# A rest of none to three tiles behind the rounds of four in a mixture-of-experts stage, in place of a rest of none or two

## The chip, the cores and the metric

One core of a Trainium2 chip runs the whole kernel in one launch. The metric is the time of the execution in microseconds (us), read as the median of several executions. The engines are TensorE (PE, with its weight loads as PEld), VectorE (DVE), ScalarE (ACT), GpSimd (POOL) and SyncE (SP), which here only issues transfers and waits. Each engine runs its own instruction stream, and they meet at semaphores.

## The reference, cut to what matters

Audio features of 64 clips by 125 frames by 64 numbers go through a context window of 5 frames, a linear layer, ReLU and a batch norm, then an attention block, then a mixture of experts. That leaves 64 x 121 = 7744 tokens of width 128. The last stage is where the change lies:

```python
# B,T,D -> 7744 tokens of 128; 4 groups of 4 experts = 16 experts, hidden width 512
tw = _routing_weights(xf, Wr, br, Wgate, bgate)   # [7744, 16]
#   the best group, and the second one if the best holds at most 0.9 of the softmax;
#   in each chosen group the best expert, and the second one by the same rule of 0.9
for e in range(16):
    h = silu(xf @ W1[e]) * (xf @ W3[e])
    out = out + tw[:, e:e + 1] * (h @ W2[e])
```

A token has one to four experts with a weight above zero. Which ones they are depends on the data, and so does the number of tokens of each expert.

## The kernel before, in words

**Routing.** The kernel computes only what the routing asks for. While the attention stage runs, each token's row is scattered into a table in HBM (`routed`), which has a region of its own for each expert. An expert's region is cut into tiles of 512 rows (`TILE`); the last tile of an expert is filled up with rows of padding.

**The list of tiles.** DVE makes a table of tiles in two steps. The first 12 (`EARLY_TILES`) are full tiles that are known after 48 of the 64 clips; `early_tiles` lists them. The others follow once all tokens are counted: `late_tiles` computes for each expert its count divided by 512, rounded up, less its tiles that are already in the first 12, and a running sum over the experts, `last_tile`. `more_tiles` turns the last number of this sum into two integers that all engines read: the tiles in whole rounds of four behind the first 16 (`SURE_TILES`), and the rest. Before the change it adds 1 and rounds down to an even number first (`whole(both, both, 2)`), so the total is rounded up to an even number and the rest is 0 or 2. A tile beyond the list is served as padding: its table entry points at a region of padding rows, and it costs the same work as any other.

**The loop over tiles.** `tiles` is called once by each of the five engines, with the engine's own `tile` and `finish`. It runs 16 tiles for certain, then loops over blocks and rounds of four tiles (L457 to L463) with a branch at each, which leave out the rounds beyond `rounds_end`; then come two branches, L464 for a rest of none and L466 for a rest of two. `finish` empties the software pipeline, in which an engine works on parts of several tiles at a time.

**One tile.** PE transposes the 512 rows (L933) and does for each of four chunks of the hidden width a gate and an up product (`scores_ps`, `pt_ps`) and, two chunks later, the down product (`o_ps` and `proj_ps` in turn), each as three matmuls L919 to L921 of high and low halves; then it transposes the result back (L949). ACT does silu (L1085) and rounds to the high halves (L1066, `hid_hi`); DVE multiplies (L1488), makes the low halves (L1453, `hid_lo`) and scales the output rows (`out_half`, L1477). POOL writes a marker (L753) once the rows of a tile are ready and issues four indirect transfers (L787) that scatter them to `planes` in HBM. SP loads weights (L546) and rows (L554) of a tile three tiles ahead.

**The end.** SP waits with `sp.wait_ge(added[k], landed)` (L618) for all scatters of all 12 output buffers, then loads the planes (L628), DVE adds them up in 16 pieces (L1520), and SP stores the result (L622). The number `landed` depends on `rounds_end` and `rest`.

Of the kernel before, what the change touches and what calls it, by code (L numbers as in the profile page):

```python
# [10 lines left out]
ALU = mybir.AluOpType  # L11
# [16 lines left out]
EXPERTS = GROUPS * PER_GROUP  # L28
# [18 lines left out]
SUB = TILE // P  # L47
# [3 lines left out]
ROWS = 4  # L51
# [3 lines left out]
SURE_TILES = -(-FEWEST_TILES // 2) * 2 // ROWS * ROWS  # L55
# [13 lines left out]
EARLY_TILES = 12  # L69
# [81 lines left out]
def audio_tower(nc, x_t, conv_w, col_params, row_params, rope_tab, attn_w, route_w, expert_w, out):  # L151
# [3 lines left out]
    with ExitStack() as ctx:  # L155
        def sb(name, shape, dt=F32):
            return ctx.enter_context(nc.sbuf_tensor(name, shape, dt))
# [99 lines left out]
        last_tile = sb("last_tile", [P, EXPERTS])  # L257
# [7 lines left out]
        more_tiles_i = sb("more_tiles_i", [P, 4], I32)  # L265
# [169 lines left out]
        def tiles(eng, tile, finish, late=None, unrolled=False):  # L435

            for t in range(EARLY_TILES if unrolled else ROWS):
                tile(t, t % ROWS)  # L440
            if not unrolled:
                with eng.Fori(1, EARLY_TILES // ROWS) as i:
                    for u in range(ROWS):
                        tile(i * ROWS + u, u)
            if late is not None:
                late()
            eng.wait_ge(table_ready, 2)
            if unrolled:
                for t in range(EARLY_TILES, SURE_TILES):
                    tile(t, t % ROWS)  # L450
            else:
                with eng.Fori(EARLY_TILES // ROWS, SURE_TILES // ROWS) as i:
                    for u in range(ROWS):
                        tile(i * ROWS + u, u)
            rounds_end = eng.value_load(more_tiles_i[0:1, 0:1], min_val=0, max_val=TILES - SURE_TILES) + SURE_TILES
            rest = eng.value_load(more_tiles_i[0:1, 1:2], min_val=0, max_val=2)
            with eng.Fori(0, ROUND_BLOCKS) as k:  # L457
                with eng.If(k * (BLOCK * ROWS) + SURE_TILES < rounds_end):
                    with eng.Fori(0, BLOCK) as j:
                        first = k * (BLOCK * ROWS) + j * ROWS + SURE_TILES  # L460
                        with eng.If(first < rounds_end):
                            for u in range(ROWS):
                                tile(first + u, u)  # L463
            with eng.If(rest < 1):  # L464
                finish(rounds_end, ROWS)
            with eng.If(0 < rest):  # L466
                for u in range(2):
                    tile(rounds_end + u, u)
                finish(rounds_end + 2, 2)
            return rounds_end, rest  # L470

        def since(t, first):
# [27 lines left out]
        def _(sp):  # L500
# [99 lines left out]
            def load_tile(t, u):  # L600
                if since(t, ROWS):
                    load_weights(t, u)
                    load_rows(t, u)
                if is_tile_no(t, SURE_TILES - 1):
                    sp.wait_ge(resid_out, 16 * (ROUTES + 1))
                    sp.dma_start(resid_flat, out_flat).then_inc(resid_in, 16)

            def late():
                sp.wait_ge(pads_in, 16 * EXPERTS)
                sp.wait_ge(scattered[1], 16 * SCATTERS * (ROUTES - EARLY_GROUPS))  # L610
            rounds_end, rest = tiles(sp, load_tile, lambda t, u: load_tile(t, u % ROWS), late, unrolled=True)
            for k in range(EARLY_TILES):
                landed = 16 * SUB
                if k < ROWS:
                    landed = (rounds_end - (EARLY_TILES - ROWS)) * (16 * SUB // ROWS)
                if k < 2:
                    landed = landed + rest * (16 * SUB // 2)
                sp.wait_ge(added[k], landed)  # L618

            def store_part(c):  # L620
# [15 lines left out]
        def _(pool):  # L636
# [158 lines left out]
            def finish(t, u):  # L795
                add_rows(t - 2, u - 2)
                add_rows(t - 1, u - 1)
            pool.wait_ge(table_ready, 1)
            tiles(pool, tile, finish, unrolled=True)

        @block.tensor
        def _(pe):
# [180 lines left out]
            def finish(t, u):  # L983
                down(t - 1, u - 1, HC - 2)
                down(t - 1, u - 1, HC - 1)
                y_transpose(t - 1)
            tiles(pe, tile, finish)

        @block.scalar
# [107 lines left out]
        def _(dve):  # L1097
# [266 lines left out]
            def table_step(ins):  # L1364
                linked[0] += 1
                ins.then_inc(table_link, 1)
                dve.wait_ge(table_link, linked[0])
# [62 lines left out]
            def whole(to, of, n):  # L1430

                shift, tmp = n.bit_length() - 1, more_tiles_i[:, 3:4]
                table_step(nc.vector.tensor_scalar(tmp, of, shift, None, ALU.logical_shift_right))
                table_step(nc.vector.tensor_scalar(to, tmp, shift, None, ALU.logical_shift_left))

            def more_tiles():

                in_rounds, in_rest, both = (more_tiles_i[:, i:i + 1] for i in range(3))
                table_step(nc.vector.tensor_scalar(both, last_tile[:, EXPERTS - 1:EXPERTS], float(EARLY_TILES + 1 - SURE_TILES), None, ALU.add))
                whole(both, both, 2)  # L1440
                whole(in_rounds, both, ROWS)
                table_step(nc.vector.tensor_tensor(in_rest, both, in_rounds, ALU.subtract))

# [26 lines left out]
            def out_half(t, u, half):  # L1470

                at = result_at(t, u)
                if half == 0:
                    dve.wait_ge(y_tok_done, t + 1)
                    dve.wait_ge(w_row_done, t + 1)
                for s in range(half * SUB // 2, (half + 1) * SUB // 2):
                    last = nc.vector.tensor_scalar(y_rows[:, at, s, :], y_tok_ps[:, s * P:(s + 1) * P],  # L1477
                                                   w_row[:, at, s, 0:1], None, ALU.mult)
                if half == 1:
                    last.then_inc(y_rows_ready, 1)  # L1480

            def tile(t, u):
                for c in range(HC):
                    dve.wait_ge(silu_done, t * HC + (c + 1))
                    dve.wait_ge(up_done, t * HC + (c + 1))
                    if since(t, 1) or c >= 2:
                        dve.wait_ge(hid_ready, t * HC + (c - 1))
                    nc.vector.tensor_tensor(hid[:, c % 2, :], silu[:, c % 2, :], up_ps[c % 2], ALU.mult).then_inc(hid_done, 1)  # L1488

                    if c == 0 and is_tile(t - 2):  # L1490
                        out_half(t - 2, u - 2, 1)
                    if c == 1:
                        weights(t, u)
                    if c == 2 and is_tile(t + 1):
                        x_rest(t + 1, u + 1)
                    if c == 3 and is_tile(t - 1):
                        out_half(t - 1, u - 1, 0)
                    hidden_lo(t, c)
                    if is_tile_no(t, 0) and c == 3:
                        late_tiles()  # L1500
                    if is_tile_no(t, 1) and c == 1:
                        read_spread(2, late_table_ps, EARLY_TILES, TABLE - EARLY_TILES)
                    if is_tile_no(t, 1) and c == 3:
                        more_tiles()
                        tables_of(2, EARLY_TILES, TABLE - EARLY_TILES)
# [3 lines left out]
            def finish(t, u):  # L1509
                out_half(t - 2, u - 2, 1)  # L1510
                out_half(t - 1, u - 1, 0)
                out_half(t - 1, u - 1, 1)
# [45 lines left out]
```

## Time and profile before

| what | value |
|---|---|
| median of 3 runs | 947.02 us |
| lowest and highest | 946.28 us, 948.98 us |
| the profiled execution's own time | 944.89 us |
| its span, first to last instruction | 943.1 us |
| mean granted TensorE clock | 0.914 of full speed |

The durations below come from the profiled execution, whose time lies 2.13 us under the median. Between its span and its time are 1.79 us in which no instruction is recorded.

### The profile page before, as it was taken

The page shows a single profiled execution, that of the slowest core. Times are in us where ns is not written, and L with a number is a line of the kernel's source. Part 1 is how long each engine was busy: PE and PEld are TensorE (multiplying, and loading weights), DVE is VectorE, ACT ScalarE, POOL GpSimd, SP SyncE. Part 2 cuts the span into 40 slices and gives each one's busy share as a digit, 9 for nine tenths or more (in the row PEclk, how much of TensorE's full clock was granted, in tenths as well). Part 3 has the DMA queues.
Part 4 walks back from the last instruction along what each step waited for, and adds up shares of the span by engine and source line. Part 5 has one row for each costly group of instructions (what it writes and reads, how often), then busy time and mean ns, then how long its engine had stood idle before and what let it go on. Part 6 is the DMA issues. An engine that isn't in the chain of part 4 may idle for free.

```text
span 943.1 us, 17696 instructions
## 1 busy us (share of the span) xinstructions
PE 746.1 (79%) x4744; PEld 560.0 (59%) x4744; DVE 749.0 (79%) x2169; ACT 590.7 (63%) x1510; POOL 546.9 (58%) x614
## 2 busy tenths in 40 slices
PE   6957888878787878888622899999999999998300
PEld 2325666666566656666521678888788888886200
DVE  0458898999999999999783688888788888887386
ACT  1337998979797989897501456666565666665200
POOL 2057655127777767877777777877444545453500
PEclk9978999999999999999855899999999999999755
DMA  9878754448332323232346998778767676663199
GB/s 219 349 318 320 267 194 181 177 148 279 103 87 60 88 57 85 65 98 62 82 131 236 365 327 275 248 271 357 295 205 261 208 258 220 240 237 144 58 425 392
DMA packets 59860, 197.81 MB, mean 210 GB/s; under 512 B 13331, under 2 KB 30284, under 8 KB 52620
## 3 DMA queue, kind: packets, MB, share of 16 engines
q1 hardware_dynamic: 42556, 166.25, 49.5%
q0 software_dynamic: 17232, 30.70, 10.6%
q8 instruction: 33, 0.54, 0.2%
q14 instruction: 39, 0.32, 0.1%
HBM read 111.64 MB, written 81.24 MB: 205 GB/s over the span
## 4 chain that ended last, share of the span: by engine, by line
PE 43%; DVE 25%; ACT 9%; DMA 7%; issue 7%; POOL 5%; SPq 1%; DVEq 0%; POOLq 0%; ACTq 0%
DVE row_low L1176 5%; DMA resid<-planes 4%; ACT probs L1020 4%; PE scores_ps L920 4%; PE pt_ps L920 4%; PE scores_ps L921 4%; PE scores_ps L919 4%; PE pt_ps L921 3%; POOL routed L769 3%; PE pt_ps L919 3%; PE proj_ps L812 2%; PE dve_ps L812 2%; ACT v_heads L1049 2%; PE o_ps L921 2%; PE act_ps L933 2%
## 5 line engine op out<-in xcount | busy, mean ns | idle before, releaser
L769 POOL DMA_INDIRECT routed<-rows_all,slots x256 | 266.7, 1042 | 81.7 <-issue 81.7
L787 POOL DMA_INDIRECT planes<-resid,out_ids x152 | 159.1, 1046 | 40.6 <-issue 35.8
L1066 ACT ACTIVATE hid_hi<-resid 128x512 fp32r<-128x512 f32 x152 | 96.2, 633 | 111.0 <-DVE resid L1488 111.0
L1020 ACT ACTIVATE probs<-scores_ps,row_low 121x121 f32<-121x121 f32 x512 | 137.9, 408 | 1.9 <-DVE row_low L1176 1.6
L1488 DVE TENSOR_TENSOR resid<-resid,pt_ps 128x512 f32<-128x512 f32 x152 | 104.4, 687 | 38.9 <-PE pt_ps L921 30.4
L1453 DVE TENSOR_TENSOR hid_lo<-resid,hid_hi 128x512 fp32r<-128x512 f32 x152 | 105.5, 694 | 21.2 <-ACT hid_hi L1066 17.5
L1085 ACT ACTIVATE resid<-scores_ps 128x512 f32<-128x512 f32 x152 | 90.8, 598 | 34.7 <-PE scores_ps L921 33.0
L1049 ACT ACTIVATE v_heads<-act_ps,bv_heads,head_mask 128x121 f32<-128x121 f32 x256 | 101.9, 573 | 0.0
L840 PE MATMUL scores_ps<-v_heads,q_cm 64*121 64x484 f32 x256 | 70.6, 622 | 25.4 <-ACT probs L1020 25.4
L1176 DVE TENSOR_REDUCE row_low<-scores_ps 121x8 f32<-121x968 f32 x64 | 74.1, 1158 | 5.1 <-PE scores_ps L840 4.6
L865 PE MATMUL pt_ps<-ident,probs 121*121 121x121 f32 x512 | 75.7, 294 | 0.0
L1028 ACT ACTIVATE probs_t<-pt_ps 121x484 f32<-121x484 f32 x128 | 71.7, 660 | 1.5 <-PE pt_ps L865 1.5
L865 PEld LDWEIGHTS pt_ps<-ident,probs 121*121 121x121 f32 x512 | 63.4, 197 | 12.8 <-issue 12.8
L919 PE MATMUL scores_ps<-x_hi,w_slot 128*128 128x512 f32 x152 | 67.2, 442 | 4.7 <-issue 2.8
L857 PE MATMUL o_ps<-probs_t,v_tok 121*32 121x121 f32 x1024 | 42.1, 283 | 36.3 <-DVE att L1169 36.3
L753 POOL TENSOR_TENSOR marker<-eps_t 128x1 f32<-128x1 f32 x38 | 9.1, 240 | 93.2 <-DVE resid L1477 92.9
L920 PE MATMUL scores_ps<-x_lo,w_slot 128*128 128x512 f32 x152 | 60.7, 399 | 0.0
L920 PE MATMUL pt_ps<-x_lo,w_slot 128*128 128x512 f32 x152 | 60.5, 398 | 0.0
L921 PE MATMUL scores_ps<-x_hi,w_slot 128*128 128x512 f32 x152 | 60.4, 397 | 0.0
L921 PE MATMUL pt_ps<-x_hi,w_slot 128*128 128x512 f32 x152 | 60.1, 396 | 0.0
L919 PE MATMUL pt_ps<-x_hi,w_slot 128*128 128x512 f32 x152 | 60.0, 395 | 0.0
L1014 ACT ACTIVATE o_sb<-o_ps 128x242 f32<-128x242 f32 x64 | 25.4, 397 | 47.1 <-PE o_ps L857 47.1
(220 smaller groups left out, 1927.0 us busy)
## 6 DMA issues: line engine op xcount, KB each, us to landing
w_slot<-halves_w SPq DMA_DIRECT2D x39, 1536.0 KB, 7.1
halves_w<-w_slot SPq DMA_DIRECT2D x14, 1536.0 KB, 6.0
rows_all<-routed SPq DMA_DIRECT2D x39, 328.0 KB, 6.8
planes<-zeros SPq DMA_DIRECT2D x12, 968.0 KB
w_raw<-expert_w SPq DMA_DIRECT2D x11, 768.0 KB, 8.4
conv_in<-planes SPq DMA_DIRECT2D x8, 968.0 KB, 13.4
resid<-planes SPq DMA_DIRECT2D x8, 968.0 KB, 18.4
routed<-pad_rows SPq DMA_DIRECT2D x16, 328.0 KB, 9.3
```

The source lines that it names most:

```text
L769: pool.indirect_dma_start(out=routed, out_offset=bass.IndirectOffsetOnAxis(ap=slots[:, g, i:i + 1], axis=0), in_=rows[:, g * R + i % R, :] ...
L787: pool.indirect_dma_start(out=planes, out_offset=bass.IndirectOffsetOnAxis(ap=out_ids[:, at, s:s + 1], axis=0), in_=y_rows[:, at, s, :], i ...
L865: mm = pe.transpose(pt_ps[0:SEQ, h // 4, (h % 4) * SEQ:(h % 4 + 1) * SEQ], probs[:, (u - 1) % 2, h, :], ident[0:SEQ, 0:SEQ])
L919: pe.matmul(ps, w_h, x_h, start=start, stop=False)
L920: pe.matmul(ps, w_h, x_l, start=False, stop=False)
L921: return pe.matmul(ps, w_l, x_h, start=False, stop=stop)
L1020: ex = nc.scalar.activation(probs[:, u % 2, h, :], scores_ps[0:SEQ, h // 4, (h % 4) * SEQ:(h % 4 + 1) * SEQ], ACT.Exp, bias=row_low[:, u % ...
L1049: cp = nc.scalar.activation(v_heads[:, u % 2, h, :], vT_ps, ACT.Identity, bias=bv_heads[:, h:h + 1], scale=head_mask[:, h:h + 1])
L1066: nc.scalar.activation(hid_hi[:, c, :], hid[:, c % 2, :], ACT.Copy).then_inc(hid_hi_done, 1)
L1176: nc.vector.tensor_reduce(row_low[:, p, :].rearrange("p (a h) -> p a h", a=2), scores_ps[0:SEQ, :, 0:4 * SEQ].rearrange("p a (h j) -> p a ...
L1453: nc.vector.tensor_tensor(hid_lo[:, c, :], hid[:, c % 2, :], hid_hi[:, c, :].bitcast(F32), ALU.subtract).then_inc(hid_ready, 1)
L1488: nc.vector.tensor_tensor(hid[:, c % 2, :], silu[:, c % 2, :], up_ps[c % 2], ALU.mult).then_inc(hid_done, 1)
```

## The change

`rest` may be 0 to 3. It is no longer rounded: `more_tiles` drops the added 1 and the rounding to an even number. In `tiles`, a rest of n tiles is run by n nested steps, each tile in a branch of its own, and behind each tile is a branch that runs `finish` if it was the last. SP's count of landed scatters of the buffers 0, 1 and 2 becomes one tile's worth (64) more for a buffer k where rest is more than k.

```diff
@@ tiles
-            rest = eng.value_load(more_tiles_i[0:1, 1:2], min_val=0, max_val=2)
+            rest = eng.value_load(more_tiles_i[0:1, 1:2], min_val=0, max_val=ROWS - 1)
...
             with eng.If(rest < 1):
                 finish(rounds_end, ROWS)
-            with eng.If(0 < rest):
-                for u in range(2):
+            for u in range(ROWS - 1):
+                with eng.If(u < rest):
                     tile(rounds_end + u, u)
-                finish(rounds_end + 2, 2)
+                    with eng.If(rest < u + 2):
+                        finish(rounds_end + u + 1, u + 1)
             return rounds_end, rest
@@ SyncE, behind the tiles
-                if k < 2:
-                    landed = landed + rest * (16 * SUB // 2)
+                if k < ROWS - 1:
+                    landed = landed + ((rest + (ROWS - 1 - k)) >> 2) * (16 * SUB)
                 sp.wait_ge(added[k], landed)
@@ VectorE, more_tiles
-                table_step(nc.vector.tensor_scalar(both, last_tile[:, EXPERTS - 1:EXPERTS], float(EARLY_TILES + 1 - SURE_TILES), None, ALU.add))
-                whole(both, both, 2)
+                table_step(nc.vector.tensor_scalar(both, last_tile[:, EXPERTS - 1:EXPERTS], float(EARLY_TILES - SURE_TILES), None, ALU.add))
                 whole(in_rounds, both, ROWS)
                 table_step(nc.vector.tensor_tensor(in_rest, both, in_rounds, ALU.subtract))
```

## Rows read from the trace of the kernel before

**Rows 1.** Busy time by stage: stretch, its length, engines' busy us (instructions), clock, DMA share, GB/s.

```profile
480.00:548.90 68.90, 34.27 (x133) 26.50 (x133) 41.60 (x135) 17.77 (x32) 53.80 (x55) 0.68 0.81 274
548.90:857.80 308.90, 307.63 (x1465) 248.07 (x1465) 258.33 (x533) 192.82 (x332) 182.61 (x201) 1.00 0.73 259
857.80:892.99 35.19, 21.07 (x98) 16.30 (x98) 18.31 (x42) 12.70 (x22) 17.23 (x20) 0.90 0.17 61
892.99:943.10 50.11, 0.00 (x0) 0.00 (x0) 34.80 (x16) 0.00 (x0) 0.00 (x0) 0.50 0.96 396
```

**Rows 2.** Page, groups of instructions: the four scatters of each tile.

```profile
L787 POOL DMA_INDIRECT planes<-resid,out_ids x152 | 159.1, 1046 | 40.6 <-issue 35.8
```

**Rows 3.** Timeline of PE, two tiles of a round and crossing to the rest; start, length, instruction.

```profile
841.23 0.60 PE L933 MATMUL act_ps<-ident,rows_all 128*128 128x128 f32 x4
850.45 0.60 PE L933 MATMUL act_ps<-ident,rows_all 128*128 128x128 f32 x4
...
860.55 0.47 PE L919 MATMUL scores_ps<-x_hi,w_slot 128*128 128x512 f32 x1 [2.80 <-issue]
...
862.71 0.60 PE L933 MATMUL act_ps<-ident,rows_all 128*128 128x128 f32 x4
...
872.00 0.60 PE L933 MATMUL act_ps<-ident,rows_all 128*128 128x128 f32 x4
```

**Rows 4.** Timeline of POOL: markers of the last four tiles, and the last scatter.

```profile
864.10 0.19 POOL L753 TENSOR_TENSOR marker<-eps_t 128x1 f32<-128x1 f32 x1 [7.18 <-DVE resid L1477]
...
872.96 0.19 POOL L753 TENSOR_TENSOR marker<-eps_t 128x1 f32<-128x1 f32 x1 [3.11 <-DVE resid L1477]
...
881.38 0.19 POOL L753 TENSOR_TENSOR marker<-eps_t 128x1 f32<-128x1 f32 x1 [2.92 <-DVE resid L1477]
...
886.52 0.20 POOL L753 TENSOR_TENSOR marker<-eps_t 128x1 f32<-128x1 f32 x1
```

**Rows 5.** The chain that ended last, 880 to 893 us: start, length, what.

```profile
880.08 0.04 DVE hid_lo L1453
...
880.69 0.61 DVE resid L1477 x2
...
890.70 2.23 DMA planes<-resid,out_ids
```

**Rows 6.** Waits, 878 us to the end: who for whom, total, times, longest.

```profile
DVE rows_all L1520 <- DMA conv_in<-planes: 14.6, 5, 13.5
...
ACT conv_in L1078 <- PE proj_ps L921: 1.8, 1, 1.8
...
PE proj_ps L919 <- DVE hid_lo L1453: 0.8, 1, 0.8
```

**Rows 7.** DVE's timeline in `more_tiles`, and PE's next wait.

```profile
542.52 0.15 DVE L1439 TENSOR_SCALAR more_tiles_i<-last_tile 128x1 int32<-128x1 f32 x1
542.70 0.15 DVE L1433 TENSOR_SCALAR more_tiles_i<-more_tiles_i 128x1 int32<-128x1 int32 x1
542.89 0.15 DVE L1434 TENSOR_SCALAR more_tiles_i<-more_tiles_i 128x1 int32<-128x1 int32 x1
...
548.86 0.66 PE L949 MATMUL dve_ps<-ident,conv_in 128*128 128x128 f32 x4 [1.05 <-ACT conv_in L1078]
```

**Rows 8.** Branches of line 461, 856 to 863 us, by sequencer: count, ns, first and last start.

```profile
L461 PEldq COMPARE_BRANCH  x3: 214/214/216, 855.8 to 857.4; - x3
...
L461 DVEq COMPARE_BRANCH  x3: 56/56/62, 859.0 to 860.2; - x3
```

**Rows 9.** DVE's sequencer at the branch of line 466, and DVE's next instruction.

```profile
L466 DVEq COMPARE_BRANCH  x1: 50/50/50, 862.4 to 862.4; - x1
...
862.80 0.69 DVE L1488 TENSOR_TENSOR resid<-resid,pt_ps 128x512 f32<-128x512 f32 x1 [3.59 <-ACT resid L1085]
```

**Rows 10.** Line 618: SP's waits for landed scatters and their register work.

```profile
L618 SPq EVENT_SEMAPHORE  x6: 17/28/24112, 855.5 to 879.8; - x6
L618 SPq FUSED_REGOPS  x1: 123/123/123, 855.3 to 855.3; - x1
```

## Prediction, made before the changed kernel was run

> **What bounds the kernel now.** I read the stages first: busy time by stretch [rows 1]. From 548.9 to 857.8 us PE is busy 307.63 of 308.90 us at the full granted clock of 1.00 (2.4 GHz), so this stretch is bound by PE alone, and anything that takes PE work out of it shortens the run by that much. Before it, from 480 to 548.9 us, PE is busy for only half the time and waits for the others. From 857.8 to 893 us the last tiles drain; the last 50.11 us have no PE work at all and move planes at 396 GB/s, DMA share 0.96.
>
> Then I counted tiles. The page has 152 scatters of line 787 [rows 2]; four belong to a tile, so 38 tiles ran: 12 + 4 certain ones, 5 rounds of four, and a rest of 2.
>
> Then the timeline of PE [rows 3]. The row transposes of two neighbouring tiles start at 841.23 and 850.45: 9.22 us for one tile. The pair in the rest, 862.71 and 872.00, is 9.29 us apart. Between the last round and the rest stands the one large hole of the loop, 2.80 us put down to issue: nothing is waited for, the sequencer works through branches.
>
> Last the end [rows 4, 5]. POOL's markers stand at 864.10, 872.96, 881.38 and 886.52. The marker at 881.38 waited for DVE's scaled rows; the one at 886.52 came when POOL was through with its own scatters. The last transfer lands at 890.70 + 2.23 = 892.93, and the stretch of the planes begins 0.06 us later [rows 1].
>
> **What the routing asks for.** Whether a tile goes depends on the data, so I counted it. The reference, run on its own inputs, gives the 16 experts 1365, 235, 776, 1376, 213, 503, 522, 511, 2146, 1308, 2008, 1882, 791, 204, 653 and 521 tokens. Rounded up to tiles of 512 these are 3, 1, 2, 3, 1, 1, 2, 1, 5, 3, 4, 4, 2, 1, 2 and 2, together 37. After 48 clips there are 13 full tiles, so all 12 early places hold real tiles and none is lost. The kernel before makes (37 + 1 - 16) = 22 of it, an even number, and so runs 38 tiles, as the trace shows; the 38th is all padding. After the change it is 37 - 16 = 21, 5 rounds and a rest of 1. Had the count been 38, the trace of before would look the same, so this is the step that the trace does not prove. The nearest edge is the expert with 511 tokens: it needs two more for a second tile.
>
> **The change part by part.**
>
> One tile less. It goes from the rest, behind the same five rounds and the same crossing. The remaining tile keeps its place, and everything from 872 us on moves forward by one tile. The sum takes 9.22 us; the bounds are the steps between the last markers and tiles, 8.86 us (864.10 to 872.96) and 9.29 us. The end is not reshaped: POOL's order of two tiles back to back stays, and its start is again DVE's `out_half` behind the last `hid_lo`. The tile's transfers (one load of weights, one of rows, four scatters) go too, but in the draining stretch the DMA share is 0.17 [rows 1], so I give them nothing.
>
> `more_tiles`. Two of DVE's small steps go, L1433 and L1434 once each. They start 0.19 us apart (542.52, 542.70, 542.89), so 2 x 0.19 = 0.38 us [rows 7]. This is in the stretch where PE waits: the next multiplication and `hid_hi` are queued behind it, and PE's next wait, 1.05 us for ACT, is longer than 0.38 and shrinks by it. Bounds: 0, if another wait steps in, and 0.38. I take 0.38, since the chain of waits goes through these steps.
>
> The new branch between the single tile and `finish`. The engines meet it side by side. On PE it costs at most 0.3 us, by the 0.21 us of a branch record [rows 8], and lies under the 0.8 us that PE then waits for `hid_lo`; on ACT it lies under 1.8 us of wait for PE [rows 6], on POOL under the 2.92 us before its marker [rows 4]. DVE has the least cover: behind `hid_lo` it goes straight to `out_half`. But its sequencer runs ahead: `hid_lo` starts at 880.08 and the next instruction is begun at 880.69 [rows 5], 0.61 us in which a branch of 0.05 us fits. Bounds: 0, and 0.4 us, from the start of the last branch of the crossing, 862.4, to the instruction behind it at 862.80 [rows 9]. I take 0. Without that cover it would be 0.4.
>
> The two branches behind `finish`, which now jump over the unused tiles. PE, ACT and POOL have nothing left to do. DVE waits 13.5 us for the first planes [rows 6]. SP has long been ahead: it is at its waits by 855.3 us and stands in them until the end [rows 10]. Nothing.
>
> SP's waits at the end. The last buffer to be filled is now number 0, where it was number 1, so the waits for 1 and 2 come behind it. Register work for them took one record of 0.123 us, ahead of all waits [rows 10]. If it is placed between waits, two such pieces come on the path: 0.25 us; if not, 0. I take 0.1 us.
>
> The sum: -9.22 - 0.38 + 0 + 0.1 = -9.5 us. Against the profiled execution's own time this is 944.89 - 9.5 = 935.4 us; against the median of the runs shown, 2.13 us higher, 947.02 - 9.5 = **937.5 us**.
>
> What the branches do is shown by the crossing. A series of branches and register steps fills PE's 2.80 us, and three of them, at L461, jump over a round of four tiles. On DVE these three start from 859.0 to 860.2 us, 0.6 us from one to the next with all the register work between [rows 8]. So jumps over four tiles' code show no stop for code here; the new ones are over one tile and a `finish`.
>
> The Trainium skill, "Runtime: NRT & Kernel Launch", section on instruction fetch, speaks against the change: a taken branch whose target lies outside the two pages of code that an engine holds makes it stop until the target page has come by DMA. The trace does not bear this out for jumps of a round of four tiles; by the row the sum stays -9.5 us, by the rule the first rival below would hold.
>
> **The rivals.** Each is set against the sum of -9.5 us.
>
> *A stop for code at the new branch.* The code of the rest grows from two tiles and one `finish` to three and three, and each engine may have to get its part when it leaves the tile for `finish`. The nearest price is the whole idle time of DVE at the crossing, 3.59 us [rows 9], at the place of least cover, in front of `out_half`. Then -9.5 + 3.6 = -5.9: 941.1 us. For it: 3.59 us did pass at the crossing. Against: they are spread over many branches, as above, and what follows the new branch is the next code in order. Chance 0.06.
>
> *The 38th tile is needed.* On the chip the logits are rounded differently and two more tokens fall to the expert with 511. Then 38 tiles run, the rest is 2, and what is left is -0.38 us, a branch between the two tiles on PE (0 to 0.4 us) and 0.1 at SP: 947 us, the same. For it: the trace can't tell. Against: two flips in one expert of 7744 tokens. Chance 0.03.
>
> *Slower.* The crossing's price is paid by the engines one after another, not side by side: PE 2.80, ACT behind it, DVE 3.59 and POOL 7.18 us of idle [rows 3, 4, 9] as a chain from the last tile's products to its scatters. Their sum without ACT's is 13.57 us; less the 9.5 that is +4.1: 951.1 us. The point where it decides is 9.5 us of added stop. For it: at the end of the loop the four are a chain, not a pipeline. Against: at the crossing the same idle times stand on top of each other, and together they made the tile only 3.0 us late on PE (862.71 is 12.26 us behind 850.45, in place of 9.22). Chance 0.01.
>
> *The forecast*: 0.90.
>
> **How the numbers follow.** Measurements of this kernel can tell about 0.3%, 2.8 us, from no change. The forecast and the code stop are both faster by more than that: 0.96. The same: 0.03. Slower: 0.01. The forecast's own terms reach from -8.86 + 0.4 + 0.25 = -8.2 us to -9.29 - 0.38 = -9.7 us, so 937.4 to 938.8; with the scatter of the runs shown, 0.7 us below and 2.0 us above their median, its own range is 936.6 to 940.8. The whole range takes in the code stop above, and below a run that stands as far under the median as the profiled one, 937.4 - 2.1: 935.0 to 941.2.
>
> **What would show it.** 148 scatters of line 787 and 37 tiles: right about the count; 152: wrong. The hole of 2.8 us at the crossing is there again. Markers: three behind the crossing, not four, the last two about 5.1 us apart. The step from the last `hid_lo` to the last `out_half` start stays 0.6 us; 1 us or more says that DVE's branch is not hidden. PE's wait of 1.05 us near 549 shrinks to 0.67. The last landing and SP's first plane load stay within 0.1 to 0.3 us. The part from there to the end stays 50.1 us; if it moves by 2 us or more, the prediction fails at a place that it takes as fixed.

## Result and the profile after

| | before | after |
|---|---|---|
| median of 6 runs each | 946.72 us | 940.03 us |
| lowest and highest | 944.49, 948.98 us | 938.24, 941.82 us |
| profiled execution: time, span | 944.89, 943.1 us | 940.12, 938.3 us |

The ratio is 0.9928, 95% interval 0.9909 to 0.9946: 6.8 us faster, with 5.1 to 8.6 us inside the interval. That is outside the 0.3% that a measurement can tell, and inside the range that was given (935.0 to 941.2 us). It is 2.5 us more than the forecast of 937.5 us, and this difference is worth following, since most stages repeat to 0.2 us from one profile of a kernel to the next (before_again, below).

The page counts the scatters, 148 in place of 152 [rows 2], so 37 tiles ran:

```profile
L788 POOL DMA_INDIRECT planes<-resid,out_ids x148 | 155.2, 1049 | 39.5 <-issue 35.1
```

Busy time by stretch, cut at the same events as [rows 1]: the end of TensorE's wait near 549 us, the end of its last product ahead of the crossing, SyncE's first load of planes (length, engines' busy us, clock, DMA share, GB/s):

```profile
480.00:548.57 68.57, 34.40 (x132) 26.57 (x132) 41.02 (x130) 17.87 (x32) 53.31 (x54) 0.67 0.82 280
548.57:858.60 310.03, 308.06 (x1465) 248.02 (x1465) 258.17 (x533) 192.82 (x332) 181.74 (x200) 1.00 0.71 255
858.60:886.77 28.17, 13.37 (x54) 10.06 (x54) 10.70 (x26) 7.03 (x12) 12.55 (x15) 0.76 0.09 30
886.77:938.30 51.53, 0.00 (x0) 0.00 (x0) 34.80 (x16) 0.00 (x0) 0.00 (x0) 0.50 0.94 385
```

The drain (from the crossing to the first load of planes), which [rows 1] show with 35.19 us, has 28.17 us now, only 7.02 less where a tile is 9.22. The planes take 51.53 us in place of 50.11. The loop ahead of the crossing takes 310.03 us in place of 308.90 for the same 1465 products. And the mean clock of the drain reads 0.76 in place of 0.90. Five places gave something back. TensorE's timeline shows the first, right behind the crossing (start, length, instruction):

```profile
861.40 0.47 PE L920 MATMUL scores_ps<-x_hi,w_slot 128*128 128x512 f32 x1 [2.85 <-issue]
...
863.26 0.63 PE L921 MATMUL proj_ps<-hid_lo,w_slot 128*128 128x512 f32 x1
...
864.11 1.05 PE L934 MATMUL act_ps<-ident,rows_all 128*128 128x128 f32 x4
...
866.50 0.39 PE L921 MATMUL pt_ps<-x_lo,w_slot 128*128 128x512 f32 x1
```

The hole of 2.85 us is the one of before (2.80) [rows 3]. But then a product takes 0.63 us in place of 0.39, up to 866.2: the granted clock is at its lower level, 1.2 in place of 2.4 GHz. In the profile of before it stays up there. The windows say it in a line each, first of the change, then of before:

```profile
862.86:866.27 3.41, 3.41 (x12) 2.72 (x11) 1.90 (x4) 0.91 (x2) 0.71 (x2) 0.50 0.01 2
...
862.00:866.00 4.00, 4.00 (x21) 3.27 (x20) 2.90 (x7) 2.28 (x5) 1.57 (x2) 1.00 0.01 2
```

The mean of the whole drain is no measure of this: in after_again, where nothing was halved behind the crossing, it still reads 0.83 (862.20 to 889.32 us), since the clock is down behind the last products too (0.50 from 882.00 us on), and these are a larger share of a shorter drain.

The second place is DVE's way through the crossing: 4.09 us of idle time, where [rows 9] have 3.59, though nothing was edited in the block loop that the engine runs through there.

```profile
864.11 0.69 DVE L1488 TENSOR_TENSOR resid<-resid,pt_ps 128x512 f32<-128x512 f32 x1 [4.09 <-ACT resid L1086]
```

The third is SyncE's step to the first load of planes. The chain that ended last shows register work and five waits (L619) between the last landing at 886.06 and the load at 886.77, of which the first pieces stand here; before, the load came at 892.99, 0.06 us behind the landing [rows 5].

```profile
883.83 2.23 DMA planes<-resid,out_ids
886.06 0.02 issue
886.08 0.14 SPq L619
886.22 0.05 issue
886.27 0.13 SPq L619
886.40 0.06 issue
```

The fourth is the stretch of the planes. Its transfers are the same 2880 packets as before, and one more, which loads code (queue, kind: packets, MB, share); first the line of before, then those of the change:

```profile
DMA packets 2880, 19.83 MB, mean 396 GB/s; under 512 B 320, under 2 KB 320, under 8 KB 2880
...
DMA packets 2881, 19.83 MB, mean 385 GB/s; under 512 B 320, under 2 KB 320, under 8 KB 2880
...
q1 hardware_dynamic: 2880, 19.83, 94.1%
q14 instruction: 1, 0.01, 0.0%
```

The load of code starts between 895 and 896 us. The third load of planes lands 9.2 us behind its issue, where it was 8.6, and DVE has to wait for it. The first line is of before, where the first four additions ran without a break; the second is the third addition of the change:

```profile
897.82 9.10 DVE L1520 TENSOR_TENSOR rows_all<-rows_all,conv_in 128x1936 f32<-128x1936 f32 x4 [13.51 <-DMA conv_in<-planes]
...
896.84 2.18 DVE L1520 TENSOR_TENSOR rows_all<-rows_all,conv_in 128x1936 f32<-128x1936 f32 x1 [0.89 <-DMA conv_in<-planes]
```

The load of planes was issued at 887.6 us and landed 9.2 us later, at 896.8, just when the addition starts. So the load itself came late; the addition did not stop for code of its own.

`more_tiles` did as expected where it stands. It has four steps left, and TensorE's next wait fell from 1.05 us [rows 7] to 0.71:

```profile
542.74 0.15 DVE L1434 TENSOR_SCALAR more_tiles_i<-more_tiles_i 128x1 int32<-128x1 int32 x1
542.93 0.15 DVE L1435 TENSOR_SCALAR more_tiles_i<-more_tiles_i 128x1 int32<-128x1 int32 x1
543.11 0.16 DVE L1442 TENSOR_TENSOR more_tiles_i<-more_tiles_i 128x1 int32<-128x1 int32 x1
...
548.57 0.66 PE L950 MATMUL dve_ps<-ident,conv_in 128*128 128x128 f32 x4 [0.71 <-ACT conv_in L1079]
```

But the gain does not last, and this is the fifth place. Some 5 us later TensorE transposes the rows of the next tile. Before, it went there without a wait; now it waits for the load of these rows (the first line is of before, the second of the change):

```profile
553.52 0.60 PE L933 MATMUL act_ps<-ident,rows_all 128*128 128x128 f32 x4
...
554.00 0.66 PE L934 MATMUL act_ps<-ident,rows_all 128*128 128x128 f32 x4 [0.61 <-DMA rows_all<-routed]
```

Counted from the end of TensorE's wait near 549 us, this transpose starts 0.77 us later than before (5.43 us behind it in place of 4.66), which is more than the 0.34 us that were won.

### The profile page after: what moved, and what is told of

It reads as the page before. It is cut to its first block, busy times and chain, and to the rows that moved or that the text cites. A ratio compares the mean times of both kernels' runs of the same rounds, so it can differ in the third digit from the quotient of the medians.

```text
span 938.3 us, 17531 instructions
## 1 busy us (share of the span) xinstructions
PE 733.1 (78%) x4700; PEld 548.7 (58%) x4700; DVE 743.4 (79%) x2151; ACT 584.4 (62%) x1500; POOL 540.2 (58%) x609
## 4 chain that ended last, share of the span: by engine, by line
PE 40%; POOL 17%; DVE 14%; issue 10%; DMA 8%; ACT 6%; SPq 3%; DVEq 0%; POOLq 0%; ACTq 0%
POOL routed L770 14%; DMA resid<-planes 4%; PE scores_ps L920 3%; PE scores_ps L921 3%; PE scores_ps L922 3%; PE pt_ps L921 3%; PE pt_ps L922 3%; PE pt_ps L920 3%; DVE row_low L1177 3%; PE proj_ps L813 2%; ACT probs L1021 2%; PE dve_ps L813 2%; PE act_ps L934 2%; PE dve_ps L950 2%; PE o_ps L922 2%
## 5 line engine op out<-in xcount | busy, mean ns | idle before, releaser
L788 POOL DMA_INDIRECT planes<-resid,out_ids x148 | 155.2, 1049 | 39.5 <-issue 35.1
L1067 ACT ACTIVATE hid_hi<-resid 128x512 fp32r<-128x512 f32 x148 | 93.7, 633 | 109.1 <-DVE resid L1488 109.1
L1488 DVE TENSOR_TENSOR resid<-resid,pt_ps 128x512 f32<-128x512 f32 x148 | 101.7, 687 | 42.0 <-PE pt_ps L922 32.8
L1453 DVE TENSOR_TENSOR hid_lo<-resid,hid_hi 128x512 fp32r<-128x512 f32 x148 | 102.7, 694 | 20.6 <-ACT hid_hi L1067 17.0
L1086 ACT ACTIVATE resid<-scores_ps 128x512 f32<-128x512 f32 x148 | 88.5, 598 | 36.7 <-PE scores_ps L922 35.0
L858 PE MATMUL o_ps<-probs_t,v_tok 121*32 121x121 f32 x1024 | 40.1, 273 | 41.1 <-DVE att L1170 41.1
L920 PE MATMUL scores_ps<-x_hi,w_slot 128*128 128x512 f32 x148 | 65.8, 445 | 4.6 <-issue 2.8
L922 PE MATMUL scores_ps<-x_hi,w_slot 128*128 128x512 f32 x148 | 59.2, 400 | 0.0
L922 PE MATMUL pt_ps<-x_hi,w_slot 128*128 128x512 f32 x148 | 58.8, 397 | 0.0
L920 PE MATMUL pt_ps<-x_hi,w_slot 128*128 128x512 f32 x148 | 58.5, 395 | 0.0
L858 PEld LDWEIGHTS o_ps<-probs_t,v_tok 121*32 121x32 f32 x1024 | 24.4, 109 | 51.9 <-issue 46.2
```

What stands on the lines that cost most here:

```text
L788: pool.indirect_dma_start(out=planes, out_offset=bass.IndirectOffsetOnAxis(ap=out_ids[:, at, s:s + 1], axis=0), in_=y_rows[:, at, s, :], i ...
L920: pe.matmul(ps, w_h, x_h, start=start, stop=False)
L922: return pe.matmul(ps, w_l, x_h, start=False, stop=stop)
L1067: nc.scalar.activation(hid_hi[:, c, :], hid[:, c % 2, :], ACT.Copy).then_inc(hid_hi_done, 1)
L1453: nc.vector.tensor_tensor(hid_lo[:, c, :], hid[:, c % 2, :], hid_hi[:, c, :].bitcast(F32), ALU.subtract).then_inc(hid_ready, 1)
```

## Experiments

The kernels of before and after the change and twelve further runs, read by stage from one profile each. "Loop" is from the end of TensorE's wait near 549 us to its first product behind the crossing; "drain" is from TensorE's first product behind the crossing to the start of the last scatter; "step" from there to SyncE's first load of planes (2.2 us of it are the scatter's landing); "planes" from that load to the end; "crossing" is DVE's idle time there. "Code" says whether a load of code lies in the stretch of the planes, "clock" whether it was halved behind the crossing. Ratios are against runs of before on the same chip; vector_single and steps_kept have two runs each, waits_reversed, sync_single and count_steps_kept four, the others six or more.

| kernel | tiles | loop | drain | step | planes | crossing | code | clock | ratio (95%) |
|---|---|---|---|---|---|---|---|---|---|
| before | 38 | 311.69 | 30.15 | 2.29 | 50.11 | 3.59 | no | up | 1 |
| before_again | 38 | 311.72 | 30.15 | 2.29 | 50.29 | 3.59 | no | up | 1.0003 (0.9986 to 1.0019) |
| branches_only | 38 | 311.67 | 30.16 | 2.74 | 50.20 | 3.59 | no | up | 0.9989 (0.9974 to 1.0003) |
| the change | 37 | 312.83 | 22.43 | 2.94 | 51.53 | 4.09 | yes | halved | 0.9928 (0.9909 to 0.9946) |
| after_again | 37 | 312.50 | 21.42 | 2.95 | 52.08 | 4.09 | yes | up | 0.9934 (0.9914 to 0.9954) |
| count_only | 37 | 311.98 | 21.36 | 2.25 | 50.18 | 4.04 | no | up | 0.9906 (0.9883 to 0.9928) |
| waits_reversed | 37 | 312.56 | 22.43 | 2.25 | 51.91 | 4.09 | yes | halved | 0.9925 (0.9905 to 0.9945) |
| sync_single | 37 | 312.04 | 21.38 | 2.24 | 51.32 | 4.09 | yes | up | 0.9927 (0.9903 to 0.9951) |
| vector_single | 37 | 312.78 | 21.31 | 2.94 | 50.15 | 4.04 | no | up | 0.9895 (0.9871 to 0.9919) |
| steps_kept | 37 | 311.70 | 20.86 | 2.94 | 50.11 | 3.58 | no | up | 0.9891 (0.9867 to 0.9915) |
| steps_and_waits | 37 | 311.73 | 20.88 | 2.24 | 50.48 | 3.58 | no | up | 0.9914 (0.9893 to 0.9934) |
| all_mended | 37 | 309.57 | 21.48 | 2.25 | 50.28 | 1.73 | no | up | 0.9878 (0.9856 to 0.9900) |
| count_steps_kept | 37 | 311.88 | 22.43 | 2.25 | 50.32 | 3.94 | no | halved | 0.9893 (0.9866 to 0.9920) |
| two_elsewhere | 37 | 312.58 | 22.45 | 2.95 | 50.30 | 3.79 | no | halved | 0.9928 (0.9910 to 0.9947) |

The loop and the drain of all_mended aren't to be set beside the others: with its shorter crossing TensorE starts earlier.

The column of the loop was in no forecast. With blocks of four, the six profiles in which `more_tiles` has its two steps give 311.67 to 311.88 us, and the seven without them 311.98 to 312.83 us. About 0.3 us of the difference stands near 830 us in each of the seven (0.6 us in two_elsewhere), the rest mostly at the wait for rows near 554 us, which comes in four of the seven and also in all_mended. What delays TensorE near 830 us is open.

**The scale: the kernel before once more.**

> The kernel before, a second time, to learn what a profile and a median of it move by themselves. Theory A (the change takes one tile, 9.2 us, and 0.3 us of table steps, and gives back some 0.6 us at SyncE's waits and 1.5 us of halved clock behind the crossing; the rest of the difference is scatter of the runs): ratio 1.000 within 0.002, 38 tiles, no stretch of halved clock between 550 us and the crossing's end in most profiles. Rival B (the new branches cost time by themselves): the same ratio; this run only sets the scale. If the halved clock of 3.4 us behind the crossing is there too, it has nothing to do with the change.

Its loop and its three late stages repeat to 0.2 us. Where the crossing lies does not: TensorE's first product behind it starts at 860.55 in one profile and 857.97 in the other. All but 0.03 us of these 2.58 us are there before the loop begins. So 2 us between medians can say less than 0.5 us in a stage.

**The changed kernel once more.**

> The changed kernel, a second time. Theory A: ratio 0.992 to 0.994 (-6 to -7.5 us), register work of 0.6 us between the last landing and the first load of planes again. The halved clock behind the crossing: if it belongs to the change it is there again; if it is chance, it may be gone, and then the gain is nearer to 8.5 us. Rival B: ratio the same, but the length from the crossing to the last scatter is again 1.5 us over the one of before less 9.22.

The clock was not halved this time, and the drain is 1.0 us shorter. Crossing and step are as in the first profile, the planes 0.55 us longer, again with the load of code. So those three belong to the kernel; the halved clock does not come every time. That the gain would then be nearer to 8.5 us did not hold: the ratio of 0.9934 is 6.3 us.

**The count alone.**

```diff
-            for u in range(ROWS - 1):
-                with eng.If(u < rest):
-                    tile(rounds_end + u, u)
-                    with eng.If(rest < u + 2):
-                        finish(rounds_end + u + 1, u + 1)
+            with eng.If(0 < rest):
+                tile(rounds_end, 0)
+                finish(rounds_end + 1, 1)
...
-                if k < ROWS - 1:
-                    landed = landed + ((rest + (ROWS - 1 - k)) >> 2) * (16 * SUB)
+                if k < 1:
+                    landed = landed + rest * (16 * SUB)
```

> The count alone: 37 tiles, the rest of one tile in the old single branch with finish in it, and SyncE's register work as before (it holds for a rest of none or one alone, which is what these inputs ask for). Theory A: 0.6 us faster than the changed kernel, since the two pieces of register work between SyncE's waits are gone; -7.5 to -9 us against before, ratio 0.9905 to 0.992. Rival B, the branches cost: 2 us or more faster than the changed kernel, ratio 0.990 or less, since no branch stands behind the tile.

The ratio of 0.9906 is 8.9 us less than before (6.8 to 11.1), so the forecast's 9.5 us lie inside; the medians are 938.05 and 947.71 us. By medians it is 3.5 us under after_again, which looks like rival B, branches that cost time. The stages say otherwise: the drain, where the new branch would have to show, is the same (21.36 and 21.42). The difference is in the step (0.70 us), the planes (1.90 us) and the loop (0.52 us).

**The branches alone.** The changed kernel with the count rounded up as before:

```diff
-                table_step(... float(EARLY_TILES - SURE_TILES), None, ALU.add))
+                table_step(... float(EARLY_TILES + 1 - SURE_TILES), None, ALU.add))
+                whole(both, both, 2)
```

> The branches alone: the changed kernel's three nested steps and its waits, but the count rounded up to an even number as before, so 38 tiles and a rest of two. Theory A: +0.2 to +1 us against before (a branch between two tiles, 0 to 0.4 us, and up to 0.6 us at SyncE, where only the register work for buffer 2 now stands behind the last landing), ratio 1.000 to 1.001. Rival B: +2 to +4 us, ratio 1.002 to 1.004.

Two tiles with a branch between them and one ahead of `finish` take 30.16 us, where 30.15 were taken without. The step is 0.45 us longer. The nested branches cost nothing on the way. The ratio, 0.9989 with 1.0003 as its upper end, leaves no room for the 2 to 4 us of rival B either; it falls. Against it the 37-tile kernels with a drain of 20.9 us give the price of a tile: 30.15 - 20.87 = 9.28 us.

**SyncE's waits in reversed order.**

```diff
-            for k in range(EARLY_TILES):
+            for k in reversed(range(EARLY_TILES)):
```

> The changed kernel with SyncE's twelve waits at the end in reversed order, so that buffer 0, the last one filled, is waited for last and its register work is done ahead. Theory A: from the last landing to the first load of planes 0.05 to 0.2 us in place of 0.71; the rest as in the changed kernel. Theory C (the stretch of the planes is 1.4 to 2 us longer in the changed kernel because a page of code is loaded among the loads of planes, 8.5 us after their start): the stretch stays 51.5 to 52 us, unless the shift moves the page out of it. Rival D (the longer stretch comes from the later start or from chance): it is 50.2 us.

The register work is now ahead of the last landing, and the first load comes 0.02 us behind it (886.47 and 886.49):

```profile
884.24 2.23 DMA planes<-resid,out_ids
886.47 0.02 issue
886.49 0.34 SPq L629
```

That settles the step. The planes still take 51.91 us, with the load of code in them. The four profiles with it start the planes anywhere from 883.48 to 889.32 us, so rival D's later start is not what decides. The medians don't show the 0.65 us: the ratio is 0.9925, that of the change 0.9928.

**Whose code: SyncE or DVE alone with a single branch.** Both are the changed kernel with the branch form of count_only for one engine (and for SyncE its register work).

> The changed kernel, but SyncE alone has the single branch with one tile and finish (enough for these inputs) and the old register work. Theory A: last landing to first load of planes 0.05 us. Theory C, if the page belongs to SyncE's code: no page of code in the stretch of the planes, which is 50.2 us; together 1.9 to 2.5 us faster than the changed kernel, as fast as the count alone. If the page belongs to another engine: the stretch stays near 51.5 to 52 us, and only 0.65 us are gained. Rival D: 50.2 to 52 us with the page still there.

> The changed kernel, but VectorE alone has the single branch. Theory C, if the page belongs to VectorE's code: no page of code in the stretch of the planes and 50.2 us for it; if it belongs to SyncE: 51.5 to 52 us with the page. SyncE's register work of 0.65 us stays in both cases. Rival D: no tie between the page and the length.

With SyncE's code short the load of code is still there, planes 51.32 us. With DVE's code short it is gone, 50.15 us. The ratios point the same way, 0.9927 and 0.9895, the second from two runs alone. First sync_single, then vector_single:

```profile
DMA packets 2881, 19.83 MB, mean 386 GB/s; under 512 B 320, under 2 KB 320, under 8 KB 2880
...
q14 instruction: 1, 0.01, 0.0%
```

```profile
DMA packets 2880, 19.83 MB, mean 395 GB/s; under 512 B 320, under 2 KB 320, under 8 KB 2880
```

**The two table steps kept.** 

```diff
+                whole(both, both, 1)
                 whole(in_rounds, both, ROWS)
```

> The changed kernel with the two small table steps kept, as a rounding to a multiple of one, which changes nothing in the numbers. Theory A: TensorE's wait near 549 us is 0.35 us longer again (1.05 in place of 0.7 us). Theory E (VectorE's way through the crossing is 0.5 us slower in the 37-tile kernels because without these steps its code lies elsewhere against the pages it is loaded in): from the last round's marker to the next one 12.7 us again in place of 13.2, so that the two steps cost next to nothing on balance. If E is wrong and a rest of one is the cause: 13.2 us.

DVE's idle time at the crossing is 3.58 us, its step from marker to marker 12.69 us, the drain 20.86 us, and the page of code has left the planes: 50.11 us. It hasn't vanished: the pages of this profile and of after_again both count 41 loads of code on queue 14, but in the 13 us ahead of the planes there are two here and one there. TensorE's wait near 549 us is 1.11 us again. So the two instructions cost 0.4 us where they stand, and with them come 0.5 us less at the crossing, 0.8 to 1.1 us less in the loop and 1.1 to 1.9 us less in the planes (51.3 to 52.1 us against some 50.2).

```profile
861.49 0.69 DVE L1489 TENSOR_TENSOR resid<-resid,pt_ps 128x512 f32<-128x512 f32 x1 [3.58 <-ACT resid L1086]
```

**Two idle instructions elsewhere.** Is it the place of the code, or what the steps do?

```diff
             steps(dve, step, route, unrolled=True)
+            for _ in range(2):
+                table_step(nc.vector.memset(more_tiles_i[:, 3:4], 0))
```

> The changed kernel, without the two table steps, but with two other small VectorE instructions (a fill of one unused column) at the place near 505 us where VectorE waits for 14 us anyway. They do no work that anything needs and move VectorE's later code by two instructions, as the kept steps did. If the place of the code is what counts: crossing 12.7 us from marker to marker, no page of code in the stretch of the planes, which is 50.1 to 50.5 us, and TensorE's wait near 549 us stays at 0.7 us; ratio 0.989 to 0.991. If the kept steps helped in another way (the time they take, or the values they make): 13.2 us and 51.3 to 52.1 us, ratio 0.993.

For the planes the place is the cause: no load of code among them, 50.30 us, while TensorE's wait stays at 0.71 us. The crossing is half way, 3.79 us. The two idle instructions brought one wait with them: the page of the profile counts 17534 instructions, against 17533 of steps_kept and 17531 of the change. So the code behind them lies at a third place, not at that of steps_kept, and this is no clean test of the crossing. VectorE's branches of the block loop, of the change, of steps_kept and of this kernel, show where the crossing's time goes: the same three, with the same durations, but about 1.6, 1.2 and 1.6 us from the first to the last start.

```profile
L457 DVEq COMPARE_BRANCH  x3: 50/56/66, 861.5 to 863.1; - x3
...
L457 DVEq COMPARE_BRANCH  x3: 50/56/66, 859.3 to 860.5; - x3
...
L457 DVEq COMPARE_BRANCH  x3: 50/56/66, 863.0 to 864.6; - x3
```

So the time is between the instructions, not in them; what this kernel gains over the change at the crossing, it gains behind these three. The ratio of 0.9928 misses its expectation of 0.989 to 0.991 and is that of the change. In the profile the halved clock took 1.5 us and the loop 0.9 us over that of steps_kept, which is part of it; whether they did so in all six runs isn't known. So a gain from the place of the code is shown in the stages, not in this kernel's median.

**Mended together.** Steps kept and waits reversed, then blocks of five rounds as well:

```diff
-BLOCK = 4
+BLOCK = 5
...
-TABLE = SURE_TILES + ROUND_BLOCKS * BLOCK * ROWS + 3
+TABLE = SURE_TILES + ROUND_BLOCKS * BLOCK * ROWS + 4
```

> The changed kernel with the two small table steps kept and SyncE's waits reversed. Theories A, C and E together: last landing to first load of planes 0.02 us, stretch of the planes 50.1 to 50.3 us with no page of code of VectorE in it, crossing 12.7 us from marker to marker; 2.5 to 4 us faster than the changed kernel, ratio to before 0.988 to 0.991. If the page's place is chance and not the code's, the stretch is 51.3 to 52.1 us again.

> The same with blocks of five rounds in place of four, so that five rounds end with a block and the crossing has no rounds of a block left to skip, only two blocks; the table of tiles gets shorter, from 83 entries to 80. Theory A (the crossing's hole is the sum of its branches and register steps, about 0.6 us for each skipped round): TensorE's hole of 2.8 us shrinks to 1 to 1.6 us, 1.2 to 1.8 us faster than the kernel above, ratio 0.986 to 0.989, and no halved clock behind it. Rival: the hole is a stop that does not depend on the number of branches, and stays 2.8 us. That the code shifts a little again could bring the page of code back (then 51.3 to 52.1 us for the planes).

steps_and_waits takes 73.6 us from the crossing to the end (20.88 + 2.24 + 50.48), against 76.9 of the change. Its planes are 0.2 us over the 50.1 to 50.3 us expected, and its ratio of 0.9914 just misses the 0.988 to 0.991; its interval and that of the change overlap. With blocks of five the crossing shrinks from 12.70 us, marker to marker, to 10.84 us, 1.86 us less, at the upper end of the 1.2 to 1.8 us expected. TensorE's hole shrinks more than the 1 to 1.6 us expected for it: it waits 0.36 us, and for DVE, which has the longer way. This kernel is faster than before and than the change: 936.53 us against 947.72 us of before on its chip, and its interval ends at 0.9900, where that of the change begins at 0.9909. Its interval overlaps that of steps_and_waits, whose median is 2.9 us higher. It is the better one for five rounds; with another number of rounds a block would again have rounds to skip, which was not run.

```profile
860.99 0.47 PE L920 MATMUL scores_ps<-x_hi,w_slot 128*128 128x512 f32 x1 [0.36 <-DVE resid L1489]
```

**The count alone with the steps kept.**

> The count alone with the two small steps kept: 37 tiles, one single branch. It tells what the nested branches cost once the code lies well. Theory A: from the crossing to the first load of planes the same as in the kernel with steps and waits mended, within 0.1 us: the nested branches cost nothing. Rival B: 0.5 us or more less. The stretch of the planes is 50.2 us by theory C if VectorE's page stays out of it.

The planes are as expected. The comparison of the drains is lost: the halved clock fell into this profile (22.43 us), while the kernel with nested branches had 20.88 without it. DVE's idle time of 3.94 us is no clean reading either, since a product of TensorE at the halved clock ended it; so what the crossing takes with the two steps is shown for the nested branches (3.58 us) and for the kernel before (3.59 us), not for a single branch with one tile.

## Why the forecast was nearly right, and where it failed

The forecast's sum again, against the stages of the change's two profiles (drain, step and planes together 5.65 and 6.10 us shorter than before: 82.55 - 76.90 and 82.55 - 76.45 us):

- **One tile less, 9.22 us.** Right; 37 tiles, and 9.28 us between the clean drains. That the 38th was padding, which the trace could not prove, held: 148 scatters.
- **`more_tiles`, 0.38 us.** Right at its place: TensorE's wait fell by 0.34 us. But the forecast had itself named 0 as a bound, "if another wait steps in", and taken 0.38; another wait did step in, 0.61 us for a load of rows at 554 us. The whole loop was 1.14 us longer than before (0.78 us in after_again), so the term gave nothing. And taking two instructions out moves all the code of DVE behind them.
- **The new branch ahead of `finish`, 0 us.** Right: 30.16 against 30.15 us (branches_only). The cover that was named held.
- **"It goes from the rest, behind the same five rounds and the same crossing."** Failed by 0.5 us: DVE's crossing took 4.09 us. With the steps kept in the same branches it is 3.58 us, and the time lies between the same instructions. That their place is the reason is the likely reading; the one test of it apart from the steps themselves gave 3.79 us at a third place.
- **SyncE's waits, 0.1 us.** The mechanism was right, its size not: 0.65 us, more than the bound of 0.25, since besides two pieces of register work of 0.13 us five waits and the gaps between all of these came on the path as well.
- **The two branches behind `finish`, "Nothing".** This is the step that failed most. The time of these branches is hidden, but DVE's longer code, lying where it does in the changed kernel, brings a load of code among the loads of planes: 1.1 to 1.9 us. The forecast looked at who waits for the branch, not at where the next code comes from. It took the 50.1 us from the first load of planes to the end as fixed and named 2 us as the sign of being wrong there; it moved by 1.42 and 1.97 us, short of the sign, but it was not fixed. The rival of a stop for code was placed in front of `finish`, where nothing showed, and its 3.59 us were neither the place nor the size.
- **The halved clock.** Not foreseen at all. In four of the profiles the drain is 22.43 or 22.45 us, 1.56 us over the clean 20.87 us, whether DVE's crossing took 3.79, 3.94 or 4.09 us; so it hides DVE's 0.5 us where it comes. Against kernels with the same crossing it costs 1.0 us.

For the first profile: -9.28 us of the tile, + 1.56 of clock and crossing, + 0.65 of the step, + 1.42 of the planes, - 0.34 of `more_tiles` and + 1.14 of the loop, together -4.85 us, which is the difference of the two profiled executions (944.89 and 940.12 us) to 0.1 us. For after_again, against before_again, the same stages come to -5.9 us. The medians say -6.8 us, 5.1 to 8.6 inside the interval. So the first sum lies a little outside the interval and the second inside it. What happens ahead of the loop moves by several us between profiles of one kernel (it begins at 548.86 and 546.25 us before, at 548.57 and 552.45 us after), and no profile can say what it adds to the medians.

So the mechanism was right for the tile itself. In count_only, whose profile has neither the page of code nor the register work nor the halved clock, the stages give -8.9 us, as the ratio does. In five places more was lost than forecast, and all five went one way. The forecast's own terms reach only to 938.8 us; the 940.03 us are inside its 936.6 to 940.8 us through the allowance for scatter alone. That the number still fell inside is in part luck.

The Trainium skill, "Runtime: NRT & Kernel Launch", "Instruction fetch mechanics", has it that an engine fetches its next page of code by DMA, and that a taken branch beyond what it holds forces such a fetch. The trace agrees that code comes by DMA, in loads of 8 KB on queue 14 (42 packets, 0.34 MB) and of 16 KB on queue 8 (34 packets, 0.56 MB), one of the first kind here at 895 us; that this page was fetched for VectorE follows from vector_single, not from a row that names the engine.

What stays open: why one packet of code of 8 KB delays the third load by 0.6 us and the end by 1.1 to 1.9 us; it is shown that the two go together in 14 profiles (four with it, 51.3 to 52.1 us; ten without, 50.1 to 50.5 us), and that both follow the place of DVE's code. The third load of planes took 9.2 to 9.5 us in the four with the page, and 8.4 to 8.6 us in before, count_only, steps_kept, steps_and_waits and two_elsewhere. Open too is what decides whether the clock falls behind the crossing. It did in four of ten profiles with 37 tiles and blocks of four, and in none of three with 38 tiles, with a hole of 2.8 us in all of them: 2.79 us in one that was halved (two_elsewhere), 2.85 us in one that was not (steps_kept). And open is what makes the loop longer without the two steps.

## What to carry to other kernels

Where a kernel's tail is bound by DMA, count the code among its transfers: after an edit of branches, look for loads of instructions in the stretch, and if one has appeared, move the code by a few instructions before giving up on the edit; judge it by the stage, since medians of a few runs scatter by as much as it gives. Where several waits stand in a row and one event is known to come last, put its wait last, so that all register work is done ahead. When a term shortens one wait, look at the next engine or load that will be waited for. And take what rounds a count up, even by one tile of padding, from the data: here it was the whole gain.

## What the runs showed of the hardware that was not expected

- Two small instructions more or less at one place of VectorE's stream went with a way through a chain of branches 320 us later of 4.09 or 3.58 us.
- The same instructions, with the same durations, had longer gaps between them: three branches of the block loop took 1.6 us from first to last start in one kernel and 1.2 us in the other.
- A load of one page of code, 8 KB, among loads of 968 KB went with an end that came 1.1 to 1.9 us later.
- The granted clock fell to 0.50 for 3.41 us behind a hole of 2.8 us in some executions and not in others of kernels with the same hole.
- From a round of four to a rest, blocks of four rounds with three left to skip cost 3.5 us over a tile's own 9.22; blocks of five with none left to skip 1.6 us.
